# A first layer that begins with its first input alone, signs written when needed, and later slots for the turns of a weight

**Trace summary.** The page is one execution under the profiler, slowest core; times in us unless marked ns, Lnnn a source line. Parts: engine busy times, 40 slices in busy tenths (PEclk is TensorE's granted clock), DMA queues, the critical chain, the costliest instruction groups (busy, mean ns, idle before and its releaser), DMA issues.

```text
span 2127.0 us, 37541 instructions
## 1 busy us (share of the span) xinstructions
PE 1933.9 (91%) x14840; PEld 1539.7 (72%) x14840; DVE 1279.1 (60%) x2554; ACT 1038.4 (49%) x1847; POOL 727.9 (34%) x1038
## 2 busy tenths in 40 slices
PE   3778998799999999999999999878899979899997
PEld 3656765678888888788888887657677747777765
DVE  4676674465666666666666655554666624676753
ACT  2424443454656655665566555633455534254542
POOL 4899992552223222322223225256000225100001
PEclk9877996897999999999999999989999979899998
DMA  2100000111112121212121211112000111000001
GB/s 94 40 6 2 2 3 2 47 35 28 41 51 60 51 60 50 60 50 60 50 60 50 60 50 48 23 40 70 1 2 2 32 31 45 6 3 2 3 2 40
DMA packets 45678, 72.47 MB, mean 34 GB/s; under 512 B 4769, under 2 KB 14113, under 8 KB 45505
## 3 DMA queue, kind: packets, MB, share of 16 engines
q1 hardware_dynamic: 35248, 52.05, 8.3%
q10 hardware_dynamic: 9776, 17.44, 3.1%
q0 software_dynamic: 480, 0.60, 0.1%
HBM read 67.44 MB, written 2.23 MB: 33 GB/s over the span
## 4 chain that ended last, share of the span: by engine, by line
PE 73%; POOL 14%; DVE 4%; issue 3%; ACT 2%; DMA 2%; SPq 0%; POOLq 0%; DVEq 0%; ACTq 0%
PE PS L1671 48%; POOL dq L822 6%; PE PS L2023 4%; POOL dq L823 4%; PE PS L1902 3%; PE PS L1790 3%; PE PS L1958 2%; PE PS L1864 2%; PE PS L1846 2%; PE PS L1687 1%; PE PS L2034 1%; PE PS L2037 1%; PE PS L2035 1%; PE PS L1884 1%; ACT fa L1018 1%
## 5 line engine op out<-in xcount | busy, mean ns | idle before, releaser
L1671 PE MATMUL PS<-wC,xT 128*128 128x256 f32 (+2 forms) x1776 | 302.7, 325 | 7.8 <-DVE xT L1449 4.5
L1018 ACT ACTIVATE fa<-PS 128x384 f32<-128x384 f32 (+1 forms) x384 | 181.5, 526 | 231.3 <-PE PS L1867 229.8
L1671 PEld LDWEIGHTS PS<-wC,xT 128*128 128x128 f32 x1776 | 258.1, 198 | 33.8 <-issue 10.1
L1353 DVE TENSOR_REDUCE small<-PS 128x3 f32<-128x384 f32 (+1 forms) x384 | 213.1, 597 | 78.2 <-PE PS L1846 76.5
L653 POOL CAST wC<-stage 128x512 fp32r<-128x512 f32 x97 | 63.0, 650 | 407.7 <-PE PS L1671 230.8
L1671 PE MATMUL PS<-wC 128*128 128x512 f32 x768 | 192.6, 407 | 10.1 <-POOL wC L861 10.1
L1671 PEld LDWEIGHTS PS<-wC 128*128 128x128 f32 x768 | 146.3, 192 | 57.9 <-issue 20.8
L861 POOL TENSOR_TENSOR wC<-fa,wC 128x512 fp32r<-128x512 f32 x64 | 85.3, 1355 | 300.3 <-ACT wC L1136 300.2
L1671 PE MATMUL PS<-xT,wC 128*128 128x256 f32 x1152 | 151.6, 291 | 2.9 <-issue 2.9
L1671 PEld LDWEIGHTS PS<-xT,wC 128*128 128x128 f32 x1152 | 143.7, 195 | 10.3 <-issue 10.3
L1671 PE MATMUL PS<-rt,wC 128*128 128x256 f32 x1152 | 149.7, 288 | 0.0
(11 more groups left out here) (269 smaller groups left out, 3828.8 us busy)
## 6 DMA issues: line engine op xcount, KB each, us to landing
fa<-scratch_G ACTq DMA_DIRECT2D x66, 256.0 KB, 4.3
stage<-in_w_l1a_q SPq DMA_DIRECT2D x32, 256.0 KB, 3.2
stage<-in_w_l1a_g SPq DMA_DIRECT2D x32, 256.0 KB, 3.1
stage<-in_w_l1a_o SPq DMA_DIRECT2D x32, 256.0 KB, 2.9
stage<-in_w_l1a_kv SPq DMA_DIRECT2D x17, 256.0 KB, 3.2
stage<-in_w_l2a SPq DMA_DIRECT2D x12, 256.0 KB, 2.8
stage<-in_w_l3a SPq DMA_DIRECT2D x12, 256.0 KB, 2.8
x<-in_x SPq DMA_DIRECT2D x4, 512.0 KB, 10.4
```

Of the source, the lines that this page charges most:

```text
L1018: E.sig(act.activation(V.pt[:, 2 * (i % 2) + j, 0:cols], PS[:, j, 0:cols], ACT.Exp, scale=c["scale"]), "pt")
L1353: E.sig(dve.tensor_reduce(nm[:, o_ % 2, 0:n, h:h + 1].rearrange("p t h -> p (t h)"), PS[:, 2 + j, 0:384 if c["causal"] else 512].rearrange ...
L1671: ins = pe.matmul(dst, a, b_, start=(i == 0), stop=(i == len(terms) - 1), skip_group_check=True)
```

**Old kernel.**

| what | us |
|---|---|
| median time of three runs | 2128.09 |
| the profiled execution's own time | 2128.74 |
| its span in the trace | 2127.0 |
| TensorE matmul busy | 1933.9 (91%) |
| VectorE, ScalarE, GpSimd busy | 1279.1, 1038.4, 727.9 |
| GpSimd's share of the chain that ended last | 14% |
| VectorE's 12 sign pieces (L1642): start, length of all | 21.53, 5.56 |
| the LoRA mask's 10 small operations (L1648 to L1652) | 28.21 to 30.22 |
| GpSimd's three bias pieces for layer 1 | 69.79, 76.99 and 83.53 to 89.81 |
| the fourth newton, the masks and layer 3's bias on GpSimd | 89.90, 93.72 and 102.87 to 110.25 |
| GpSimd's lookup for layer 3 | 110.36 to 331.6 |
| first matmuls of layer 2 | 390.88 |

**Computes.**

```python
def conn_dense(kernel, x):
    w = jnp.where(kernel, 1.0, -1.0)          # a boolean matrix of 512 x 512 gives signs
    return x @ w
def ei_dense(x, kernel, scale, p):            # p = 0.8
    ne = round(x.shape[-1] * p)
    xx = jnp.concatenate([x[..., :ne], -p / (1.0 - p) * x[..., ne:]], axis=-1)
    return scale * conn_dense(kernel, xx)
def _L0_ffn_ref(x, k0, s0, k1, s1, k2, s2):
    h = jax.nn.relu(s0 * conn_dense(k0, x)) * 2.0
    h = jax.nn.relu(ei_dense(h, k1, s1, P)) * 2.0
    return ei_dense(h, k2, s2, P)
...
x = x + 0.5 * _L0_ffn_ref(_layernorm(x), ...)     # layer 0
x = x + _L0_attn_ref(_layernorm(x), ...)          # layer 1: causal attention, 32 heads
x = x + 0.5 * _L0_ffn_ref(_layernorm(x), ...)     # layer 2: the same weights as layer 0
x = x + 0.5 * _L1_ffn_ref(_layernorm(x), ...)     # layer 3: a weight looked up from 4-bit codes
...                                               # layers 4 to 11
```

**Modification.**

- The first input transfer has a semaphore of its own, which alone the first norm awaits; the other three are awaited behind the signs of the second matrix.
- The signs are written one matrix at a time: the first before the first product's operand, the second behind it, the third in the first step of layer 0. The constant factors become immediates; those from a loaded column have a semaphore of their own. TensorE waits for each matrix where it uses it.
- GpSimd no longer makes the bfloat16 identity; ScalarE does. The constants are signalled before GpSimd's loads are awaited.
- One bias piece instead of three stands before the fourth `newton` and the masks, the other two behind.
- The LoRA mask is made before layer 2 instead of before layer 0.
- The turns of layer 3's weight lie in slots 18, 32, 49 and 66 instead of 18, 29, 42 and 55.

```diff
--- before.py
+++ after.py
@@ -116,7 +116,7 @@
 
 FIRST_SLOT, LAG, LAST_SLOT = -6, 6, 78
 CLOADS = 160
-WEIGHT_SLOTS = {18: 0, 29: 1, 42: 2, 55: 3}
+WEIGHT_SLOTS = {18: 0, 32: 1, 49: 2, 66: 3}
 
 
 def extras(c, slot):
@@ -239,7 +239,7 @@
             return ctx.enter_context(nc.sbuf_tensor(name, [parts, cols], dt))
 
         S = {n: sem("s_" + n) for n in [*INCS, *(
-            "x_in consts pads cload u8load l1load wload0 wload1 wprep0 wprep1 wdq wdqT wdqE idx dtr winS tri sp1 spa gin gmm gready gtT gstore osto "
+            "x_first x_in ident consts facs pads cload u8load l1load wload0 wload1 wprep0 wprep1 wdq wdqT wdqE idx dtr winS tri sp1 spa gin gmm gready gtT gstore osto "
             "poolc dvec actc pec").split()]}
         led = Ledger(INCS)
 
@@ -541,6 +541,12 @@
 
                     E.need_layer("res", 0)
                     softmax_pre(l)
+                if l == 2:
+                    E.link(dve.tensor_copy(lcnt[:, 0:4], lst.bitcast(I32)))
+                    for b in range(BATCH):
+                        E.link(dve.tensor_scalar(lcnt[:, 4:8], lcnt[:, 0:4], float(b), None, ALU.is_le))
+                        E.link(dve.tensor_reduce(lcnt[:, 8 + b:9 + b], lcnt[:, 4:8], AX.X, ALU.add))
+                    E.link(dve.tensor_scalar(lmask, lcnt[:, 8:12], rnum, None, ALU.is_equal))
                 if l == 3:
                     dve.wait_ge(S["l1load"], 48)
                     E.link(dve.tensor_copy(winh, winr))
@@ -674,7 +680,7 @@
                         E.sig(sp.dma_start(f32(V.qT[64 * j + 48:64 * j + 49, k, :, :]), f32(mrow[4 * j:4 * j + 4, :])), "mr", 16)
 
             for b in range(BATCH):
-                sp.dma_start(x[:, 2 * b:2 * b + 2, :], dram["x"][b].rearrange("(t p) d -> p t d", p=P)).then_inc(S["x_in"], 16)
+                sp.dma_start(x[:, 2 * b:2 * b + 2, :], dram["x"][b].rearrange("(t p) d -> p t d", p=P)).then_inc(S["x_in" if b else "x_first"], 16)
                 if b == 0:
                     sp.dma_start(fa[:, 2048:2048 + 3 * 512].bitcast(I32), dram["k_l0f"]).then_inc(S["u8load"], 16)
 
@@ -726,23 +732,18 @@
             for dst, src in loads:
                 pool.dma_start(dst, src).then_inc(S["cload"], 16)
             E.link(pool.memset(ident, 0.0))
-            E.link(pool.affine_select(out=ident, in_=ident, compare_op=ALU.not_equal, fill=1.0, base=0,
-                                      pattern=[[-1, P]], channel_multiplier=1))
-            E.link(pool.tensor_copy(identb, ident))
+            pool.affine_select(out=ident, in_=ident, compare_op=ALU.not_equal, fill=1.0, base=0,
+                               pattern=[[-1, P]], channel_multiplier=1).then_inc(S["ident"], 1)
             E.link(pool.memset(ones65, 0.0))
             for r in (0, 32, 64):
                 E.link(pool.memset(ones65[r:r + 1, :], 1.0))
+            pool.memset(epscol, EPS).then_inc(S["consts"], 1)
 
             pool.wait_ge(S["cload"], 16 * len(loads))
             E.link(pool.tensor_scalar(scl[:, 3:4], scl[:, 2:3], 0.5, None, ALU.mult))
-            E.link(pool.memset(facs[:, 0:1], 2.0))
-            E.link(pool.memset(facs[:, 1:2], -1.0))
-            E.link(pool.memset(facs[:, 2:3], 4.0))
-            E.link(pool.memset(facs[:, 3:4], -2.0))
             E.link(pool.tensor_scalar(facs[:, 4:5], rfac, 2.0, None, ALU.mult))
-            E.link(pool.tensor_scalar(facs[:, 5:6], rfac, -1.0, None, ALU.mult))
-            pool.memset(epscol, EPS).then_inc(S["consts"], 1)
-            pool.wait_ge(S["consts"], 1)
+            pool.tensor_scalar(facs[:, 5:6], rfac, -1.0, None, ALU.mult).then_inc(S["facs"], 1)
+            pool.wait_ge(S["facs"], 1)
             def prepare(ch, slot, landed, n):
 
                 _, kind, hi, lo = ch
@@ -807,7 +808,7 @@
                 newton(0, n)
                 if n == 3:
                     causal_masks()
-                straight("l0a", 5 * n, 5 * n + 5 if n < 3 else None)
+                straight("l0a", (0, 5, 10, 11)[n], (5, 10, 11, 13)[n])
             straight("b1f")
 
 
@@ -1187,9 +1188,12 @@
                 ln_hi(0)
 
 
+            act.wait_ge(S["ident"], 1)
+            act.activation(identb, ident, ACT.Copy)
             act.wait_ge(S["consts"], 1)
             E.to(None)
             ln_hi(0)
+            act.wait_ge(S["facs"], 1)
             layers(dict(l0f=l0f, ffn=ffn, softmax=softmax, l1a=l1a), pre=lambda l: None)
 
 
@@ -1284,6 +1288,8 @@
                     if b:
                         E.to(l, b - 1)
                         add_res(b - 1, (4, 5), scl[:, 3:4])
+                    if (l, b) == (0, 0):
+                        signs(2)
                     if l == 0:
                         unpack(2 * b)
                     hidden(b, 1)
@@ -1307,6 +1313,13 @@
                     if has_norm(l, b):
                         ln_lo((b + 1) % 2)
                     add_res(b, (2 * (b % 2), 2 * (b % 2) + 1), 0.5)
+
+            def signs(m):
+
+                for k in range(KT):
+                    by = (2.0, -1.0) if m == 0 else (4.0, -2.0) if (k + 1) * P <= EI else (facs[:, 4:5], facs[:, 5:6])
+                    ins = dve.tensor_scalar(w0f[m][:, k, :], kbytes[:, m, k, :], by[0], by[1], ALU.mult, ALU.add)
+                ins.then_inc(S["wdq"], 1)
 
             def unpack(part):
 
@@ -1631,25 +1644,14 @@
 
 
             E.to(None)
-            dve.wait_ge(S["x_in"], 16 * BATCH)
+            dve.wait_ge(S["x_first"], 16)
             ln_rows(0)
-
-            dve.wait_ge(S["consts"], 1)
             dve.wait_ge(S["u8load"], 16)
-            for m in range(3):
-                for k in range(KT):
-                    f = 0 if m == 0 else (2 if (k + 1) * P <= EI else 4)
-                    ins = dve.tensor_scalar(w0f[m][:, k, :], kbytes[:, m, k, :], facs[:, f:f + 1],
-                                            facs[:, f + 1:f + 2], ALU.mult, ALU.add)
-                    if k == KT - 1:
-                        ins.then_inc(S["wdq"], 1)
+            signs(0)
             ln_lo(0)
-
-            E.link(dve.tensor_copy(lcnt[:, 0:4], lst.bitcast(I32)))
-            for b in range(BATCH):
-                E.link(dve.tensor_scalar(lcnt[:, 4:8], lcnt[:, 0:4], float(b), None, ALU.is_le))
-                E.link(dve.tensor_reduce(lcnt[:, 8 + b:9 + b], lcnt[:, 4:8], AX.X, ALU.add))
-            E.link(dve.tensor_scalar(lmask, lcnt[:, 8:12], rnum, None, ALU.is_equal))
+            dve.wait_ge(S["facs"], 1)
+            signs(1)
+            dve.wait_ge(S["x_in"], 16 * (BATCH - 1))
             layers(dict(l0f=l0f, ffn=ffn, softmax=softmax, l1a=l1a), pre=dve_pre(E, dve))
 
 
@@ -1690,6 +1692,8 @@
             def l0f(l):
 
                 def hidden(b, m):
+                    if l == 0 and b == 0:
+                        pe.wait_ge(S["wdq"], m + 1)
                     E.to(l, b)
                     for ft in range(KT):
                         src = (lambda k, s: xT(b % 2, s)[:, k, :]) if m == 0 else (lambda k, s: hid[:, 0, s, k, :])
@@ -1700,6 +1704,8 @@
 
                 def output(b):
                     E.to(l, b)
+                    if l == 0 and b == 0:
+                        pe.wait_ge(S["wdq"], 3)
                     E.need("h2l", 2)
                     E.need("res", 0)
                     for t in range(TT):
@@ -2060,7 +2066,6 @@
             pe.wait_ge(S["consts"], 1)
             E.to(None)
             ln_T()
-            pe.wait_ge(S["wdq"], 3)
             layers(dict(l0f=l0f, ffn=ffn, softmax=softmax, l1a=l1a), pre=pe_pre(E, pe))
 
     led.check()
```

**Forecast.** The prediction took the kernel's start to be bound by latencies, with GpSimd's chain and TensorE's taking turns at ending last up to the first attention layer's end. 19 + 3.3 - 1.7 = 20.6 us, taken as 20: 2108 us, range 2102 to 2116.

**After the run.** Run time went down by 1.1%.

The changed kernel takes 2106.8 us (median of 4 runs, 2104.62 to 2108.99) against 2128.6 us of the kernel before in the same set: ratio 0.9891, 95% interval 0.9876 to 0.9907. A second set on another occasion gave 0.9892 (0.9865 to 0.9918).

A forecast was written before the change was run, and what follows sets the result against it.

The forecast's parts named there:

- The start: Kernel start: first norm at about 5 to 10 us, next moments at about 19.5 instead of 30.25, all behind 10.7 earlier.
- The order of the bias pieces: Before layer 1: TensorE's 11.3 us wait for the fourth newton shrinks to about 1; layer 1 begins at about 94 us.
- The turns' wait: Last turn of layer 3's weight: TensorE's 3.3 us wait for the lookup's last part goes, the turn lying 11 slots later.
- its way to the slower side: Layer 1: later turns hold their bank, TensorE's lower clock lasts longer; some 25 us lost, about 2133 us; chance slower 0.03.
- The mask: Before layer 2's moments: the LoRA mask's ten small operations, 2 us, give back about 1.7 us on the path.

**Why the prediction was right, and which of its terms were not.**

The forecast was 2108 us with a range of 2102 to 2116; 2106.8 us was measured, 2112.31 us in the second set. The sum holds, but two of its terms missed in opposite directions; that it came out within 2 us in the first set is in part luck.

**The main cause.** Two edits made the gain, about half of it each, and each takes a wait away. First, VectorE began with one input of four: with all four awaited again and all else changed, the kernel took 2120.03 us, so by the ratios (0.9949 against 0.9891) this wait is about 12 us. Second, with the turns in later slots TensorE no longer reaches the last turn of layer 3's weight before GpSimd has looked that part up: the kernel before with nothing changed but the slots took 2118.64 us against 2129.95, 11.3 us less (7.5 to 15.1 by the interval). Of these some 4 us are the wait and the turn itself.

**They meet at the turn.** From the second batch's moments to the end of GpSimd's lookup it took 301.4 us before and 301.7 after, so starting earlier moved that end by 12 us only (331.6 to 319.5 us), while layer 1's beginning moved by 18.8 us. With the early start but the old slots TensorE waited 6.34 us at the turn instead of 3.25, and only 7.4 us of gain by the medians, 9.2 by the ratio, were left. The prediction reckoned the two as terms that add, with the later turn taking the wait away wholly. That was right: the slots alone and all the rest alone gain 19 to 21 us together, against 22 to 23 for the whole change, which is within the intervals, and in the changed kernel TensorE waits for no part of the lookup.

**The start: right.** The next moments were put at 19.5 us, limited by the factors rather than by the input, and transposes 10.7 us earlier. They came at 17.84 us and 12.4 us earlier. The factors were ready at 16.33 us instead of 17.61, in equal parts because the load that GpSimd awaits for them landed sooner (it went on at 15.52 us instead of 16.16) and because GpSimd no longer fills the four constant columns first; and the four sign pieces took 1.5 us instead of the forecast 1.84. Layer 1 was forecast at about 94 us with TensorE waiting about 3 us for the last bias piece; it began at 93.93 us after a wait of 6.85 us: the last piece came when forecast, and TensorE was ready sooner.

**The order of the bias pieces: oversized.** One piece instead of three ahead of the fourth newton was to let some 8 us of layer 1's earlier beginning reach the end. With the three pieces ahead again, layer 1 began 6.0 us later, and the time was 2113.46 us against 2112.31 us side by side; an earlier pair was at 2106.64 us against 2106.8. By the ratios the order is worth 1 to 5 us, with intervals that reach from a loss to more than the forecast. Another pair is plainer, though it differs in the order of the signs and the mask as well: the changed kernel with all inputs awaited first begins layer 1 10.4 us earlier than the kernel before with the new slots alone, begins layer 2 0.6 us later, and took 2120.03 us against 2118.64, by the ratios (0.9949 against 0.9947) a gain of 5 us at most. The idle time was not removed, but moved: instead of 10.1 us before the fourth transposes TensorE idles 5.3 us directly before layer 1. The twelve matmuls behind that wait took 2.90 us; without it they take 1.66 us. In the runs side by side the first stretch of layer 1 was granted 0.65 of 2.4 GHz, against 0.84 with the old order, and the lead of 6.0 us was gone by the ninth turn of maxima. The step that failed is the silent one, that a stage which begins earlier runs at the same speed: four traces with the new order have that first stretch at 0.65 to 0.71, four with the old order at 0.78 to 0.85. That the wait directly before layer 1 is the reason for the lower clock, and the clock the whole reason for the slower stretches, was not isolated.

**The turns' wait: undersized.** The forecast counted the 3.3 us of TensorE's waits and no more; the slots alone gave 11.3 us. Of these some 4 us are the wait and the turn's own 1.09 us, which left the stretch around the wait: without them it took 15.27 to 15.87 us at a clock of 0.56 to 0.66 in four runs, against 19.81 at 0.54. In two other runs it took 11.85 and 12.67 us at 0.86 and 0.73, and with the new slots alone the stretch ahead ran at 1.00 instead of 0.91. Why the clock was higher there stays open: in the kernel before it had been at 0.50 for 10.6 us when the wait began, so the wait did not bring it down. So the clock, which the forecast named as its way to the slower side, went with gains as well as losses: some 3 to 8 us were missing from the bias order's term, and about 8 came on top of the slots'.

The Trainium skill's page "TensorE: Matmul & The Clock Gate", section "What's actually happening", says that the throttled rate is the default state and activity releases it. The trace agrees in the first product of layer 1: behind an idle 5.3 us TensorE was granted 0.50 of 2.4 GHz, the lower of its two levels, for 2.66 us, and behind 1.05 us it was granted 1.00. It does not agree in the 10.63 us ahead of the old turn, where 0.50 was granted with TensorE busy for 10.13 us.

**The mask: seen, and no more.** The ten small operations were to cost 1.7 us before layer 2's moments. From layer 2's first product to the next transposes it is now 8.23 us instead of 6.46, 1.8 us more, as TensorE's timeline shows, before:

```profile
390.88 4.06 PE L1671 MATMUL PS<-xT,wA 128*128 128x256 f32 x32 [0.88 <-DVE x L1462]
...
397.34 1.27 PE L1687 MATMUL PS<-ident,fa 128*128 128x128 f32 x8 [2.40 <-ACT fa L957]
```

and after:

```profile
366.53 4.06 PE L1673 MATMUL PS<-xT,wA 128*128 128x256 f32 x32 [0.88 <-DVE x L1475]
...
374.76 1.73 PE L1689 MATMUL PS<-ident,fa 128*128 128x128 f32 x8 [4.18 <-ACT fa L958]
```

From layer 2's begin to the end the profiled runs of the two kernels differ by 0.3 us, while two runs of the changed kernel differ by 6.6 (1736.4 and 1743.0 us), so what of it reaches the end can't be told; it was not tried apart.

**What to carry to other kernels.**

When one engine's chain feeds a late consumer, an earlier start moves the consumer as well as the chain: look up where the chain ends after the change, and move the consumer behind that point, as the later turns did here. The length of a wait on TensorE in the trace need not be what its removal gives: moving the turns behind a wait of 3.25 us gave 11.3 us, and moving an idle time from one stage to the beginning of the next gave little or nothing. Read the granted clock ahead of each wait as well as behind it, in more than one run, before putting a slow stretch down to the wait. A sum can come out right with two terms wrong; only a run of each part alone showed it here.

**What the runs showed of the hardware.**

- The granted clock can be down while TensorE is busy: 0.50 of 2.4 GHz (the lower level) over 10.63 us with 10.13 us of matmuls, ahead of the wait of 3.25 us in the kernel before. The same stretch was granted 0.56 to 0.86 in runs without the wait, 0.57 and 0.86 in two runs of one kernel; these are mixtures of the two levels 1.2 and 2.4 GHz.
- The same matmuls of 128x256 took 2.90 us for twelve behind an idle 5.3 us (granted 0.50), and 1.66 us where TensorE had worked up to 1.05 us before (granted 1.00).
- Of four input transfers that were issued within 2 us, the first landed in 3.7 us and the slowest took 12.9 us; one semaphore for all had charged the last one's time to the first user, which began at 16.64 us instead of 4.55.
- Runs of the changed kernel spread from 2100.29 to 2114.69 us in one set, more than the bias order's effect.
